# Writing out the loop over the middle images of an eight-image hybrid network kernel

## The chip, the cores and the metric

The kernel runs on one core of a Trainium2 chip. The metric is the device time of one execution in microseconds (us); the time of a kernel is the median of its runs. Five engines work side by side, each with its own instruction stream: PE (TensorE, matrix products; its weight loads are shown as PEld), DVE (VectorE), ACT (ScalarE), POOL (GpSimd, which here issues gathers) and SP (SyncE, which here issues all other DMAs). They meet only at semaphores.

## The reference

Input x is 8 images of 32 x 32 positions with 128 channels, in float32. Every image goes through six residual steps:

```
x = x + deformable_conv(group_norm(x))        # 9 taps, 4 gathered corners each, 27 offset/mask channels
x = x + ranked(corr(group_norm(x)))           # 1024 x 1024 correlation, every row sorted, 128 ranks kept
t = tokens(x)                                 # 1024 tokens of 128 channels
t = t + window_attention(layer_norm(t))       # windows of 4, 16 and 32 keys
t = t + moe1(layer_norm(t))                   # 8 experts, the best 2 kept, GELU
t = t + state_space(layer_norm(t))            # convolution of 4, 8 heads, scan over the tokens, gated
t = t + moe2(layer_norm(t))                   # 8 experts of 341 hidden units, the best 2 kept, SiLU gate
```

Images do not depend on each other.

## The kernel before

Work is staged by image. "F" is the first part of an image (group norm, offsets, gathers, deformable convolution, correlation), "S" the sort on DVE, "C" attention, first experts and state-space step, "M" the second experts. C and M work on halves of 512 tokens. The program is a pipeline over bodies, and body i holds F of image i+1, S of image i, C of the second half of image i-1 and of the first half of image i, and M of image i-1. There are ten bodies, i from -1 to 8. Bodies -1, 0, 7 and 8 lack parts; bodies 1 to 6 are full and alike.

Within a body each engine has one order, a string of letters written out by hand (`ORDER`, for instance `DVE_full`), one letter for each step that a generator of F, S, C or M hands over. `weave` (L1720) reads the string and emits the steps. All full bodies use the same strings.

Synchronization is by semaphores that only count up. The value that a wait asks for is worked out by `img` (L338) and `unit` (L342) from the body number i, the half and a step within the half. `Chain` (L350) is DVE's own link: each operation counts a semaphore up, and `wait` (L359, the wait itself on L360) holds the next dependent one until it has. Other waits that the prediction speaks of: L1711 and L1712, where DVE waits for ACT and PE ahead of a product of the second experts (L1713), and L1474, where DVE waits ahead of the state-space step's `dtx` (L1476) for ACT's `dtr` (L1404).

`run` (L1735) emits the bodies for ACT, DVE, POOL and PE. Bodies -1, 0, 1, 7 and 8 are called with a Python number, so each of their waits holds a constant. Bodies 2 to 6 are one loop of the engine (L1740, five passes): there i is a register, every wait value that depends on i is worked out by register instructions, and at the end of a pass the engine compares and branches back. SP has its own copy (L1760 to L1787): bodies -1, 0 and 1, a loop over 2 to 5 (L1781, four passes), then bodies 6, 7 and 8 written out. SP also takes i into two DMA addresses: the load of the next image (L486) and the store of a half of the result (L1573). Each engine loops for itself; there is no barrier at the end of a pass.

A full body ends on DVE with the ranked sum `tc` of the image's second half (L936), and the next body starts with the statistics `mst` (L959).

Of the kernel before, what the change touches and what calls it, by code (L numbers as in the profile page):

```python
# [146 lines left out]
def build(nc, A, IMGS=IMAGES):  # L147
# [3 lines left out]
    with ctx:  # L151
# [261 lines left out]
        def sp_zero_quads(sp):  # L413

            sp.wait_ge(prep, 1)
            flat = quads.rearrange("a b -> (a b)").rearrange("(p n) -> p n", p=P)
            n = flat.shape[1]
            step = UT * TOK
            za = srt_a[:].rearrange("p a b -> p (a b)")
            for o in range(0, n, step):  # L420
                w = min(step, n - o)
                sp.dma_start(flat[:, o:o + w], za[:, 0:w]).then_inc(loaded, 16)
                n_loads[0] += 1
# [42 lines left out]
        def others_prep(eng):  # L466
            eng.wait_ge(early, 16 * 2)
            eng.wait_ge(loaded, 16 * n_loads[0])
            eng.wait_ge(prep, 5)
# [13 lines left out]
        def sp_x(sp, i):  # L483
            sp.wait_ge(sem["conv"], img("conv", i, 0))
            settle(sp)
            sp.dma_start(x_tok[:], A["x"][bass.ds(i, 1)].rearrange("a (t r) w c -> (a r w) t c", t=NT)).then_inc(sem["x_in"], 16)  # L486

        def sp_F(sp, i):
            q = quads.rearrange("(y x) (s c) -> y x s c", x=CELL, c=C)
            for t in range(NT):  # L490
                if t % 4 == 0:
                    sp.wait_ge(sem["xn_tok"], img("xn_tok", i, t // 4 + 1))
                    settle(sp)
                if t == 0:
                    sp.wait_ge(sem["gath0"], img("gath0", i, 0))
                    settle(sp)
                    sp.wait_ge(sem["gath1"], img("gath1", i, 0))
                    settle(sp)
                for dy in range(2):
                    for dx in range(2):  # L500
                        there = q[ROWS * t + 1 - dy:ROWS * t + 1 - dy + ROWS, 1 - dx:1 - dx + WIDTH, 2 * dy + dx]
                        sp.dma_start(there, xn_tok[:, t]).then_inc(sem["quad_out"], 16)
                if t % 4 == 3:
                    yield
# [1215 lines left out]
        def weave(eng, name, kind, gens):  # L1720

            for letter in ORDER[name + kind]:
                next(gens[letter])
            for gen in gens.values():
                assert next(gen, "end") == "end"
# [5 lines left out]
        def kind_of(first, sort, second):  # L1731
            return {(1, 0, 0): "_fill", (1, 1, 0): "_early", (1, 1, 1): "_full", (0, 1, 1): "_late", (0, 0, 1): "_drain"}[
                (int(first), int(sort), int(second))]

        def run(eng, body, start=None):  # L1735

            body(-1, True, False, False)
            body(0, True, True, False)
            body(1, True, True, True)
            with eng.Fori(2, IMGS - 1) as i:  # L1740
                body(i, True, True, True)
            body(IMGS - 1, False, True, True)
            body(IMGS, False, False, True)

        def second_of(make, eng, i, sort, second):

            if second and sort:
                return both(make(eng, i - 1, 1), make(eng, i, 0))
            if second:
                return make(eng, i - 1, 1)  # L1750
            if sort:
                return make(eng, i, 0)
            return both()

        def experts_of(make, eng, i, second):
            return both(make(eng, i - 1, 0), make(eng, i - 1, 1)) if second else both()
# [3 lines left out]
        @block.sync  # L1760
        def _(sp):
            sp_x(sp, 0)
            sp_load(sp)
            sp_zero_quads(sp)
            others_prep(sp)

            def body(i, first, sort, second, more=True):
                weave(sp, "SP", kind_of(first, sort, second),
                      dict(F=sp_first(sp, i, first, more), C=second_of(sp_C, sp, i, sort, second), M=experts_of(sp_M, sp, i, second)))

            def sp_first(sp, i, first, more):
                if first:
                    yield from sp_F(sp, i + 1)
                    if more:
                        sp_x(sp, i + 2)
                    yield

            body(-1, True, False, False)
            body(0, True, True, False)
            body(1, True, True, True)  # L1780
            with sp.Fori(2, IMGS - 2) as i:  # L1781
                body(i, True, True, True)
            body(IMGS - 2, True, True, True, False)
            body(IMGS - 1, False, True, True)
            body(IMGS, False, False, True)
            for h in range(2):
                sp.wait_ge(sem["out%d" % h], 16 * IMGS)  # L1787

        @block.scalar
        def _(act):  # L1790
            act.wait_ge(prep, 1)

            def body(i, first, sort, second):
                weave(act, "ACT", kind_of(first, sort, second),
                      dict(F=act_F(act, i, sort, first), C=second_of(act_C, act, i, sort, second), M=experts_of(act_M, act, i, second)))

            run(act, body)

        @block.vector
        def _(dve):  # L1800
            dve_prep(dve)

            def body(i, first, sort, second):
                weave(dve, "DVE", kind_of(first, sort, second),
                      dict(F=dve_pre(dve, i + 1) if first else both(),
                           S=both(dve_S(dve, i, 0), dve_S(dve, i, 1)) if sort else both(),
                           C=second_of(dve_C, dve, i, sort, second), M=experts_of(dve_M, dve, i, second)))

            run(dve, body)

        @block.gpsimd
        def _(pool):
            others_prep(pool)

            def body(i, first, sort, second):
                if first:
                    for _ in pool_F(pool, i + 1):
                        pass

            run(pool, body)  # L1820
# [63 lines left out]
```

## Time and profile before

| | |
|---|---|
| time, median of 3 runs | 4934.46 us (4929.53 to 4936.54) |
| the profiled execution's own time | 4926.88 us |
| its span, first to last instruction of the program | 4925.1 us |
| DVE busy | 4278.7 us, 87% |
| PE busy | 3975.1 us, 81% |
| ACT busy | 2954.3 us, 60% |
| POOL busy | 894.7 us, 18% |
| mean granted clock of PE | 0.893 |

The profile gives for each engine when an operation ran, how long, and what ended the idle time before it. Instructions of an engine's sequencer (register arithmetic, branches, semaphore waits) are not counted as busy; they are listed under the engine's name with a q (DVEq, ACTq, PEldq for PE's). "issue" as the end of an idle time means that the profile shows nothing that the engine waited for. The numbers of the body ends used below are the starts of DVE's `tc` (L936) of the second halves: 732.5, 1282.7, 1836.0, 2392.3, 2948.9, 3505.3 and 4064.4 us, the ends of bodies 0 to 6.

### The profile page before, as it was taken

The page shows a single profiled execution, that of the slowest core. Times are in us where ns is not written, and L with a number is a line of the kernel's source. Part 1 is how long each engine was busy: PE and PEld are TensorE (multiplying, and loading weights), DVE is VectorE, ACT ScalarE, POOL GpSimd, SP SyncE. Part 2 cuts the span into 40 slices and gives each one's busy share as a digit, 9 for nine tenths or more (in the row PEclk, how much of TensorE's full clock was granted, in tenths as well). Part 3 has the DMA queues.
Part 4 walks back from the last instruction along what each step waited for, and adds up shares of the span by engine and source line. Part 5 has one row for each costly group of instructions (what it writes and reads, how often), then busy time and mean ns, then how long its engine had stood idle before and what let it go on. Part 6 is the DMA issues. An engine that isn't in the chain of part 4 may idle for free.

```text
span 4925.1 us, 59870 instructions
## 1 busy us (share of the span) xinstructions
PE 3975.1 (81%) x19410; PEld 2674.8 (54%) x19410; DVE 4278.7 (87%) x5380; ACT 2954.3 (60%) x7241; POOL 894.7 (18%) x580
## 2 busy tenths in 40 slices
PE   5747748989798988989798988989798987767587
PEld 3616424667456654567456654566456653545354
DVE  1098999999999999999999999999999999999521
ACT  4526526687467846687467846687467855555452
POOL 2317000242005300242005300242005210000000
PEclk8878869999899988999799988999799988978798
DMA  4314100232013210232013210232013210010001
GB/s 131 98 35 124 35 0 18 75 101 69 5 43 110 79 36 18 75 102 68 7 43 110 79 36 18 67 104 67 13 43 109 71 40 13 22 29 27 10 22 39
DMA packets 226079, 269.71 MB, mean 55 GB/s; under 512 B 26831, under 2 KB 188506, under 8 KB 225626
## 3 DMA queue, kind: packets, MB, share of 16 engines
q0 software_dynamic: 46080, 151.03, 10.6%
q1 hardware_dynamic: 179674, 114.65, 7.9%
q8 instruction: 167, 2.74, 0.2%
q14 instruction: 158, 1.29, 0.1%
HBM read 242.25 MB, written 23.34 MB: 54 GB/s over the span
## 4 chain that ended last, share of the span: by engine, by line
PE 38%; DVE 33%; issue 12%; ACT 9%; DMA 4%; POOL 3%; SPq 1%; DVEq 0%; another core or an unknown queue 0%; ACTq 0%; POOLq 0%
PE bank L597 6%; PE bank L1633 4%; PE bank L1628 4%; PE bank L1613 3%; PE bank L1298 3%; POOL gath L759 3%; DMA gath<-quads,idx 3%; DVE srt_b L873 2%; DVE srt_b L881 2%; DVE srt_a L796 2%; DVE srt_b L796 2%; PE bank L569 2%; PE bank L1225 2%; PE bank L1218 2%; DVE srt_a L893 2%
## 5 line engine op out<-in xcount | busy, mean ns | idle before, releaser
L759 POOL DMA_INDIRECT gath<-quads,idx x576 | 894.5, 1553 | 3083.4 <-DVE idx L722 2005.3
L597 PE MATMUL bank<-diag,gath 128*128 128x128 f32 x4608 | 612.4, 295 | 167.6 <-DMA gath<-quads,idx 166.8
L639 ACT ACTIVATE diag<-ident,w 128x128 f32<-128x128 f32 x2304 | 704.6, 393 | 20.3 <-DVE w L737 20.2
L597 PEld LDWEIGHTS bank<-diag,gath 128*128 128x128 f32 x4608 | 591.3, 210 | 203.1 <-DMA gath<-quads,idx 126.9
L1613 PEld LDWEIGHTS bank<-e2w,act 128*128 128x128 f32 (+1 forms) x3072 | 409.8, 198 | 161.7 <-issue 157.3
L1628 PE MATMUL bank<-mu_t,e2w 128*128 128x512 f32 (+1 forms) x768 | 424.0, 635 | 86.4 <-DMA e2w<-moe_w_t 39.9
L1633 PE MATMUL bank<-gated_u,e2w 128*128 128x512 f32 (+1 forms) x768 | 426.1, 638 | 34.2 <-DVE act L1713 31.9
L1713 DVE TENSOR_TENSOR act<-act,bank 128x512 f32<-128x512 f32 (+1 forms) x384 | 261.3, 680 | 180.0 <-PE bank L1633 159.5
L1613 PE MATMUL bank<-e2w,act 128*128 128x128 f32 (+1 forms) x3072 | 415.0, 282 | 1.6 <-DVE act L1713 1.6
L873 DVE TENSOR_TENSOR srt_b<-srt_a 128x1024 f32<-128x1024 f32 x192 | 351.3, 1830 | 1.2
L881 DVE TENSOR_TENSOR srt_b<-srt_a 128x1024 f32<-128x1024 f32 x192 | 351.0, 1828 | 0.0
L1681 ACT ACTIVATE act<-bank 128x512 f32<-128x512 f32 (+1 forms) x384 | 227.7, 593 | 201.5 <-PE bank L1628 198.8
L1681 ACT ACT_TABLE_LOAD x199 | 255.3, 1283 | 11.9 <-PE bank L1628 8.8
L672 ACT ACTIVATE cols<-bank 128x384 f32<-128x384 f32 x192 | 93.0, 484 | 245.1 <-PE bank L597 235.7
L1633 PEld LDWEIGHTS bank<-gated_u,e2w 128*128 128x128 f32 (+1 forms) x768 | 131.3, 188 | 186.7 <-issue 140.0
L794 DVE TENSOR_TENSOR srt_b<-srt_a 128x2048 f32<-128x2048 f32 x96 | 219.6, 2287 | 1.4
L794 DVE TENSOR_TENSOR srt_a<-srt_b 128x2048 f32<-128x2048 f32 x96 | 219.5, 2286 | 0.9
L796 DVE TENSOR_TENSOR srt_a<-srt_b 128x2048 f32<-128x2048 f32 x96 | 219.2, 2284 | 0.0
L796 DVE TENSOR_TENSOR srt_b<-srt_a 128x2048 f32<-128x2048 f32 x96 | 219.2, 2283 | 0.0
L901 DVE TENSOR_TENSOR srt_a<-srt_b 128x2016 f32<-128x2016 f32 (+1 forms) x96 | 211.8, 2206 | 0.9
L903 DVE TENSOR_TENSOR srt_a<-srt_b 128x2016 f32<-128x2016 f32 (+1 forms) x96 | 211.7, 2205 | 0.0
L1628 PEld LDWEIGHTS bank<-mu_t,e2w 128*128 128x128 f32 (+1 forms) x768 | 122.1, 188 | 148.3 <-issue 62.1
(348 smaller groups left out, 8161.5 us busy)
## 6 DMA issues: line engine op xcount, KB each, us to landing
e2w<-moe_w_t SPq DMA_DIRECT2D x256, 170.5 KB
quads<-xn_tok SPq DMA_DIRECT2D x256, 64.0 KB
e1w<-L_ffn_w SPq DMA_DIRECT2D x256, 64.0 KB, 1.9
e2w<-moe_w_t SPq DMA_DIRECT2D x256, 64.0 KB
gath<-quads,idx POOLq DMA_INDIRECT x576
e2w<-moe_w_t SPq DMA_DIRECT2D x128, 42.5 KB
x_tok<-x SPq DMA_DIRECT2D x8, 512.0 KB, 4.1
out<-tm SPq DMA_DIRECT2D x16, 256.0 KB, 2.3
```

The lines of the kernel that those rows point to most:

```text
L597: ins = T.matmul(FB[q % 2][:, k * P:(k + 1) * P], gath[:, g % 2, k, s * C:(s + 1) * C], diag[:, g % 2, 4 * k + s], start=(s == 0), stop=(s ...
L639: ins = SC.activation(diag[:, g % 2, n], ident[:], ACT.Copy, scale=w[:, n:n + 1])
L759: pool.indirect_dma_start(gath[:, g % 2, k], None, quads, bass.IndirectOffsetOnAxis(idx[:, TG * g + k:TG * g + k + 1], 0)).then_inc(sem["g ...
L794: V.tensor_tensor(dst[:, :, 0:size // 2], lo, hi, ALU.max)
L796: return V.tensor_tensor(dst[:, :, size // 2:size], lo, hi, ALU.min)
L873: V.tensor_tensor(out_lo, lo, hi, ALU.max)
L881: link.put(V.tensor_tensor(out_hi, lo, hi, ALU.min))
L1613: ins = T.matmul(MB[2][:, t * P:(t + 1) * P], act2[0:m, n % ACT2_SLOTS, t * P:(t + 1) * P], e2w[0:m, e % 2, W2 + k * C:W2 + (k + 1) * C], ...
L1628: T.matmul(MB[r % 2][0:m, :], e2w[:, e % 2, k * P:k * P + m], mu_t[:], start=True, stop=True).then_inc(sem["m_ps"], 1)
L1633: T.matmul(MB[r % 2][0:m, :], e2w[:, e % 2, W3 + k * P:W3 + k * P + m], gated_u[:], start=True, stop=True).then_inc(sem["m_ps"], 1)
L1681: SC.activation(act2[0:m, n % ACT2_SLOTS], MB[r % 2][0:m, :], ACT.Silu).then_inc(sem["m_sb"], 1)
L1713: V.tensor_tensor(act2[0:m, n % ACT2_SLOTS], act2[0:m, n % ACT2_SLOTS], MB[r % 2][0:m, :], ALU.mult).then_inc(sem["hh"], 1)
```

## The change

The two engine loops become Python loops. Bodies 2 to 6 (on SP 2 to 5) are then emitted one after the other with a number for i, as body 1 is already. The orders, the operations, the buffers and the semaphores stay. What goes are the register instructions for wait values and addresses and the compare-and-branch at the end of each pass; what comes is four more copies of the body's instructions on each of ACT, DVE, POOL and PE, and three more on SP.

```diff
--- before.py
+++ after.py
@@ -1737,7 +1737,7 @@
             body(-1, True, False, False)
             body(0, True, True, False)
             body(1, True, True, True)
-            with eng.Fori(2, IMGS - 1) as i:
+            for i in range(2, IMGS - 1):
                 body(i, True, True, True)
             body(IMGS - 1, False, True, True)
             body(IMGS, False, False, True)
@@ -1778,7 +1778,7 @@
             body(-1, True, False, False)
             body(0, True, True, False)
             body(1, True, True, True)
-            with sp.Fori(2, IMGS - 2) as i:
+            for i in range(2, IMGS - 2):
                 body(i, True, True, True)
             body(IMGS - 2, True, True, True, False)
             body(IMGS - 1, False, True, True)
```

## Rows read from the trace of the kernel before

**Rows 1.** The page: busy time, share of the span, instructions by engine.

```profile
PE 3975.1 (81%) x19410; PEld 2674.8 (54%) x19410; DVE 4278.7 (87%) x5380; ACT 2954.3 (60%) x7241; POOL 894.7 (18%) x580
```

**Rows 2.** Windows, bodies 1 to 6: length, then busy PE, PEld, DVE, ACT, POOL, clock, DMA.

```profile
732.50:1282.70 550.20, 482.46 (x2426) 326.11 (x2426) 531.01 (x672) 369.22 (x906) 118.95 (x72) 0.93 0.21 60
1282.70:1836.00 553.30, 483.43 (x2427) 327.30 (x2426) 533.46 (x671) 369.75 (x906) 120.74 (x72) 0.93 0.20 60
1836.00:2392.30 556.30, 484.69 (x2427) 328.10 (x2426) 533.44 (x672) 369.65 (x906) 118.92 (x72) 0.92 0.20 59
2392.30:2948.90 556.60, 485.97 (x2428) 326.70 (x2426) 533.20 (x672) 369.26 (x906) 116.86 (x72) 0.92 0.20 59
2948.90:3505.30 556.40, 485.55 (x2427) 326.63 (x2426) 533.15 (x672) 369.20 (x906) 117.26 (x72) 0.92 0.20 59
3505.30:4064.40 559.10, 484.32 (x2427) 327.25 (x2426) 533.63 (x671) 369.50 (x906) 120.29 (x72) 0.92 0.20 58
```

**Rows 3.** Lines L1740 and L1781: durations ns min/median/max, first and last start.

```profile
L1740 PEldq COMPARE_BRANCH  x5: 83/3490/3642, 1830.8 to 4059.5; - x5
...
L1740 ACTq COMPARE_BRANCH  x1: 45/45/45, 1833.7 to 1833.7; - x1
...
L1740 DVEq COMPARE_BRANCH  x1: 63/63/63, 1836.1 to 1836.1; - x1
L1740 ACTq FUSED_REGOPS  x1: 41/41/41, 1836.4 to 1836.4; - x1
L1740 DVEq FUSED_REGOPS  x1: 74/74/74, 1839.2 to 1839.2; - x1
...
L1781 SPq COMPARE_BRANCH  x4: 40/45/55, 1777.3 to 3445.0; - x4
```

**Rows 4.** DVE's timeline at two body starts; line L959's idle time, all.

```profile
1283.28 0.67 DVE L959 BATCH_NORM_STATS2 mst<-tm 128x6 f32<-128x128 f32 x3
...
1836.02 0.69 DVE L936 TENSOR_TENSOR tc<-x_tok,srt_a 128x512 f32<-128x512 f32 x1
1839.29 0.29 DVE L959 BATCH_NORM_STATS2 mst<-tm 128x6 f32<-128x128 f32 x1 [2.58 <-issue]
...
  issue: 9.8, 4
```

**Rows 5.** Register instructions of three DVE wait lines, body 3.

```profile
L360 DVEq ALU_OP  x263: 40/40/47, 1840.2 to 2390.8; - x132
...
L1711 DVEq ALU_OP  x47: 40/40/40, 1890.7 to 2313.7; - x47
...
L1712 DVEq ALU_OP  x47: 40/40/40, 1891.6 to 2313.8; - x47
```

**Rows 6.** DVE's waits, total us, times, longest: bodies 1, 5, 6 in turn.

```profile
DVE dtx L1476 <- ACT dtr L1404: 4.0, 2, 2.3
DVE act L1713 <- PE bank L1633: 3.7, 2, 3.5
...
DVE dtx L1476 <- ACT dtr L1404: 5.5, 2, 3.8
...
DVE act L1713 <- PE bank L1633: 4.9, 4, 2.2
```

**Rows 7.** DMA queues of instructions: packets, MB, share; body 1, then body 3.

```profile
q8 instruction: 20, 0.33, 0.3%
q14 instruction: 16, 0.13, 0.1%
...
q8 instruction: 22, 0.36, 0.3%
q14 instruction: 22, 0.18, 0.1%
```

**Rows 8.** Timeline of ACT and DVE inside body 1.

```profile
1025.91 0.60 ACT L1681 ACTIVATE act<-bank 128x512 f32<-128x512 f32 x1
1026.54 0.69 DVE L1713 TENSOR_TENSOR act<-act,bank 128x512 f32<-128x512 f32 x1 [2.18 <-issue]
```

## The prediction

> **What bounds the kernel now.** I read the page's busy shares first [rows 1]: DVE is busy for 87% of the span, PE for 81%. An average over stages says little, so next I cut the span at the ends of the bodies and asked for the busy time of each engine in bodies 1 to 6 [rows 2]. There DVE is busy for 531 to 534 us of 550 to 559 us, over 95%, and PE for 482 to 486 us. DVE sets the length of a full body: what delays DVE's next instruction costs nearly its own length, and what delays another engine costs only where DVE then waits for it.
>
> The same table holds the comparison that this prediction rests on. Body 1 is already written out, with a constant in each wait; bodies 2 to 6 do the same 672 DVE operations inside the loop. Body 1 takes 550.2 us, the looped ones 553.3, 556.3, 556.6, 556.4 and 559.1 us: longer by 3.1, 6.1, 6.4, 6.2 and 8.9 us, 30.7 us together. The rest of the views serve to tell which part of this belongs to the loop and which to chance.
>
> DVE's busy time is what both sides share least ambiguously. It is 531.01 us in body 1 and 533.15 to 533.63 us in the looped ones [rows 2], so 2.45, 2.43, 2.19, 2.14 and 2.62 us more, 11.8 us together. Length less busy time is DVE's idle time: 19.2 us in body 1, then 19.8, 22.9, 23.4, 23.25 and 25.5 us, or 18.9 us more over the five.
>
> **The change part by part.** *Branch back.* At the end of body 2 DVE's branch starts at 1836.1 us, and the first instruction behind it, the setting up of the next pass's registers, at 1839.2 us [rows 3]. DVE's last operation of the body starts at 1836.02 us and lasts 0.69 us, the next starts at 1839.29 us after 2.58 us of idle time that no semaphore explains [rows 4]. Between bodies 1 and 2, which no branch parts, the same operation starts at 1283.28 us, 0.6 us after the body's end at 1282.7 us, with no idle time marked [rows 4]. There are four passes that branch back, and the four unexplained gaps at this line sum to 9.8 us [rows 4]. All of it is DVE's, on the path, and goes: 9.8 us. The other engines' branches add nothing to it. ACT stands from 1833.7 to 1836.4 us [rows 3], while it has to wait for DVE's operation of 1836.02 us anyway; PE's branch takes up to 3.6 us from 1830.8 us on and is over before DVE moves again. SP's branch takes 45 ns [rows 3]. Should DVE come back sooner, PE and ACT are no longer stopped either, so nothing late is uncovered there; body 1's passage into body 2 is exactly the passage that the change makes of the other four.
>
> Here the Trainium skill speaks against most of this term. Its page "Advanced Engine Details and Errata", section "Control Flow Timing", gives a compare-and-branch about 108 ns. By that figure four branches would be worth 0.4 us, my estimate from that page, and the sum below would be 18.2 us. The branch instruction's own record agrees in size, 63 ns on DVE, but the gap behind it, 2.58 us, does not [rows 3, 4]; the measurement decides.
>
> *Register arithmetic.* In a looped body three wait lines alone make DVE's sequencer run 263, 47 and 47 register instructions of 40 ns [rows 5], 14.3 us. Bounds for what this costs: 0 if all of it runs beside the operation before, and 14.3 us a body, 71 us for five, if none does. The operation before usually lasts longer than the few register instructions ahead of the next, so I expect the low end; the busy times say how low. The same operations cover 2.1 to 2.6 us more in every looped body, since a successor that is issued later overlaps its predecessor's tail less. That difference repeats in five bodies within 0.5 us, so I take all of it as the loop's: 11.8 us.
>
> *Waits for engines that have register arithmetic too.* The rest of the idle time is 18.9 - 9.8 = 9.1 us over five bodies. Part of it is ACT and PE being late by their own register instructions: DVE waits 4.0 us for `dtr` in body 1 and 5.5 us in body 5 [rows 6]. Part is chance: at L1713 DVE waits for PE 3.7 us in body 1 and 4.9 us in body 6 [rows 6], and body 6 alone holds 2.7 us more than body 5. Bounds: 0 and 9.1 us. I take two thirds, 6 us, nearer to the upper end because the wait for `dtr` has a cause that repeats.
>
> *Added code.* Four more copies of the body have to be brought in. Body 1 brought in 20 and 16 packets of instructions, 0.46 MB; body 3, inside the loop, 22 and 22, 0.54 MB [rows 7]. A pass therefore fetches its code anew already, and more of it. Cost of the longer program: 0 as the value, with the bounds under the rivals.
>
> *SP's addresses.* The image load and the stores take constants. SP issues them far ahead or at the end of M, off DVE's path; 0 us, and if that cover were gone, some register instructions of the 40 ns kind per image, under 1 us in all, as an estimate from the row of DVE.
>
> Sum: 9.8 + 11.8 + 6 = 27.6, say 28 us off. The profiled execution took 4926.9 us and would take 4899 us. It is 7.6 us under the median of the runs, so against the median I expect 4934.5 - 28 = 4906.5 us.
>
> **The rivals.** *Only the branches count.* The 2.4 us of busy time and the waits would be body 1's good fortune, and only the 9.8 us go: 4924.7 us against the median. For it: there is only one full body written out to compare with. Against: five looped bodies agree with each other on busy time and differ from the one.
>
> *Given back at PE.* DVE gets ready sooner, but the products of M set the pace of the middle of a body, and what DVE gains it waits at L1713. The time would be within 5 us of before, 4930 us. For it: DVE does wait there in each body I looked at [rows 6]. Against: body 1 has no more such waits than the looped bodies, and is short all the same.
>
> *Slower: written-out code starves DVE.* In straight code each new block of instructions must arrive before its first instruction is due. Place: DVE inside bodies 2 to 6, at the end of a block. Price: a wait like that behind the branch, 2.58 us [rows 4]. It decides from three such waits a body on, since 3 x 2.58 = 7.7 us exceeds the mean excess of 30.7 / 5 = 6.1 us. With four a body the loss is (4 x 2.58 - 6.1) x 5 = 21 us, 4955 us. For it: body 1 holds one idle time of 2.18 us on DVE that the profile calls "issue" [rows 8]. Against: ACT's operation on the same tile starts at 1025.91 us and runs 0.60 us, to 1026.51 us, and DVE's starts at 1026.54 us [rows 8], so DVE waited for ACT and not for code; body 1 shows no other. The Trainium skill, page "Runtime: NRT & Kernel Launch", section "Instruction fetch mechanics", says that crossing into a new block of code is mostly hidden, which that body bears out.
>
> *All of the register arithmetic counts.* 71 us for DVE and 9.8 us for branches: 4853 us. Body 1 against body 2, 3.1 us apart, excludes it nearly.
>
> **How the numbers follow.** The forecast gets 0.75, only branches 0.12, given back 0.07, slower 0.04, all of the arithmetic 0.02. This kernel's measurement tells about 0.2% from no change, 9.9 us. The branches alone come to just that, so I split that case, 0.07 faster and 0.05 the same. Faster: 0.75 + 0.02 + 0.07 = 0.84; same: 0.05 + 0.07 = 0.12; slower 0.04. The forecast's own range runs from 30.7 us off plus the 3.5 us by which medians may sit off (half of the shown spread), 4900 us, to the branches and busy time alone, 21.6 us off and 3.5 us on top, 4916 us. The stated range adds at the top the case of branches alone, 4925 us, and at the bottom the case that each of the five bodies also sheds 1.4 of the 3.7 us that body 1 waits at L1713 [rows 6], 7 us: 4893 us.
>
> **What would show it.** Right: on DVE no idle time ahead of L959 that is put to "issue"; no register instructions at L360, L1711 and L1712; DVE busy about 531 us in each of bodies 2 to 6; these bodies 549 to 553 us long, nearly alike; bodies -1, 0, 1, 7 and 8 as before. The branch term is wrong if gaps of over 2 us stay at the body starts, the busy term if DVE's bodies still hold 533 us, the wait term if the idle time in them stays over 21 us. The prediction as a whole is wrong if bodies 2 to 6 come out at 555 us or more, or if idle time of 2 us and more put to "issue" shows up inside them.

## The result and the profile after

The changed kernel takes 4911.65 us (median of 8 runs, 4906.83 to 4916.94); the kernel before, run beside it, 4933.61 us (8 runs, 4922.94 to 4936.54). The ratio is 0.9963 with a 95% interval of 0.9953 to 0.9973, so 13 to 23 us are saved; the two medians lie 22 us apart, near the upper end. A second timing of the same two kernels later gave 0.9947 (0.9932 to 0.9961). The whole first interval lies beyond the 0.2% that can be told from no change: the kernel became faster.

The profiled execution took 4910.64 us against 4926.88 us before, with a span of 4908.8 us. The page's line of busy times, which answers to [rows 1]:

```profile
PE 3958.7 (81%) x19410; PEld 2667.5 (54%) x19410; DVE 4267.6 (87%) x5380; ACT 2954.4 (60%) x7241; POOL 884.1 (18%) x580
```

The next view is the table of windows of the changed kernel, cut at the ends of bodies 0 to 7, with the columns of [rows 2]: length, then busy time of PE, PEld, DVE, ACT and POOL, clock, DMA.

```profile
733.80:1284.60 550.80, 480.10 (x2426) 325.00 (x2426) 531.00 (x671) 369.28 (x906) 118.15 (x72) 0.93 0.21 60
1284.60:1835.20 550.60, 479.54 (x2428) 323.27 (x2426) 530.98 (x672) 369.03 (x906) 115.32 (x72) 0.93 0.20 60
1835.20:2387.20 552.00, 483.81 (x2426) 328.32 (x2426) 531.02 (x672) 369.22 (x906) 116.77 (x72) 0.92 0.21 60
2387.20:2939.80 552.60, 482.28 (x2426) 326.57 (x2426) 531.17 (x671) 369.77 (x906) 119.37 (x72) 0.93 0.21 60
2939.80:3493.00 553.20, 484.89 (x2428) 328.69 (x2426) 531.46 (x671) 369.76 (x906) 117.31 (x72) 0.92 0.20 60
3493.00:4045.60 552.60, 480.79 (x2427) 325.69 (x2426) 531.40 (x672) 369.81 (x906) 119.72 (x72) 0.93 0.20 59
4045.60:4585.60 540.00, 369.32 (x1556) 228.67 (x1554) 522.60 (x638) 260.81 (x557) 0.00 (x0) 0.84 0.07 21
```

Bodies 2 to 6 take 2761.0 us together; before, 2781.7 us [rows 2], so 20.7 us went where the code changed. DVE's busy time fell to the 531 us of body 1 in all of them, 10.85 us less together. DVE's idle time fell from 114.8 to 105.0 us, 9.8 us. The span shrank by 16.3 us only, since parts that were not changed came out otherwise: body 7 took 4.1 us more, body 1 and the work ahead of it 1.9 us more, and what follows body 7 1.6 us less (20.7 - 4.1 - 1.9 + 1.6 = 16.3). The same stretch of body 7 in the kernel before, same columns:

```profile
4064.40:4600.30 535.90, 367.00 (x1556) 228.53 (x1554) 522.72 (x638) 260.67 (x557) 0.00 (x0) 0.83 0.07 21
```

The third view lists the idle time of DVE ahead of line L959, where the changed kernel answers to the last row of [rows 4]: who ended it, total us, times.

```profile
its engine sat idle before it (us, times) until:
  ACT tbu L1117: 8.2, 2
  ACT td L1259: 3.7, 5
```

The entry "issue: 9.8, 4" is gone. DVE's sequencer, at the wait line that answers to the first of [rows 5], now runs waits alone over the whole span, with no register instruction, and the code of body 3 came in with as many packets as that of body 1 in [rows 7]. The line's instructions (count, ns, first and last start), then the queues of instructions in body 3 (packets, MB, share):

```profile
L360 DVEq EVENT_SEMAPHORE  x112: 21/21/50, 55.4 to 4794.6; - x112
...
q8 instruction: 20, 0.33, 0.2%
q14 instruction: 16, 0.13, 0.1%
```

### The profile page after: what moved, and what is told of

Its sections match the earlier page's. It is cut to its first block, busy times and chain, and to the rows that moved or that the text cites. A ratio compares the mean times of both kernels' runs of the same rounds, so it can differ in the third digit from the quotient of the medians.

```text
span 4908.8 us, 56286 instructions
## 1 busy us (share of the span) xinstructions
PE 3958.7 (81%) x19410; PEld 2667.5 (54%) x19410; DVE 4267.6 (87%) x5380; ACT 2954.4 (60%) x7241; POOL 884.1 (18%) x580
## 4 chain that ended last, share of the span: by engine, by line
DVE 41%; PE 36%; ACT 9%; issue 6%; POOL 4%; DMA 4%; SPq 1%; DVEq 0%; POOLq 0%; ACTq 0%
PE bank L597 5%; POOL gath L759 4%; PE bank L1298 3%; PE bank L1633 3%; PE bank L1628 3%; DMA gath<-quads,idx 3%; PE bank L1613 3%; DVE srt_b L794 3%; DVE srt_b L881 3%; DVE srt_b L796 3%; DVE srt_a L893 2%; DVE srt_b L873 2%; DVE srt_a L794 2%; DVE srt_a L796 2%; PE bank L569 2%
## 5 line engine op out<-in xcount | busy, mean ns | idle before, releaser
L759 POOL DMA_INDIRECT gath<-quads,idx x576 | 883.9, 1535 | 3075.4 <-DVE idx L722 1990.3
L1713 DVE TENSOR_TENSOR act<-act,bank 128x512 f32<-128x512 f32 (+1 forms) x384 | 261.0, 680 | 183.6 <-PE bank L1633 160.8
```

Source lines behind the costliest of these rows:

```text
L759: pool.indirect_dma_start(gath[:, g % 2, k], None, quads, bass.IndirectOffsetOnAxis(idx[:, TG * g + k:TG * g + k + 1], 0)).then_inc(sem["g ...
L1713: V.tensor_tensor(act2[0:m, n % ACT2_SLOTS], act2[0:m, n % ACT2_SLOTS], MB[r % 2][0:m, :], ALU.mult).then_inc(sem["hh"], 1)
```

## The experiments

Theory A was the prediction's: the gap behind DVE's branch is the time in which the code behind it comes in, register arithmetic costs DVE a further 11 us of overlap, and the other engines' loops cost next to nothing. Its rivals differ by run. The code shown is the part of each edit that matters. Ratios are to runs of the kernel before on the same chip.

### The loop with its branch announced

```diff
-            with eng.Fori(2, IMGS - 1) as i:
+            with nc.Fori(2, IMGS - 1, engines=bass.OrderedEngineSet([eng.engine]), hint_back_edge=True) as i:
```

Theory A (the gap behind DVE's branch is the coming in of the code, 9.8 us in all, and register arithmetic is a separate 11 us of lost overlap): no idle time of 2 us put to issue ahead of L959, bodies 3 to 6 about 2.5 us shorter than before, DVE busy still 533 us a body, time about 10 us under the kernel before, 4924 us. Theory B (the gap has another cause, say the setting up of registers for the pass): the gaps of 2.3 to 2.6 us stay and the time stays at 4934 us.

Measured: 4923.64 us against 4935.83 us, ratio 0.9978 (0.9969 to 0.9987). DVE's timeline at the passage from body 2 to 3 (start, us, operation, idle time before), the branch of PE over all passes (ns, as in [rows 3]), and the windows of bodies 3 to 6:

```profile
1839.64 0.69 DVE L936 TENSOR_TENSOR tc<-x_tok,srt_a 128x512 f32<-128x512 f32 x1
1840.50 0.87 DVE L959 BATCH_NORM_STATS2 mst<-tm 128x6 f32<-128x128 f32 x4 [0.17 <-issue]
...
L1740 PEldq COMPARE_BRANCH  x5: 88/362/403, 1834.5 to 4052.7; - x5
...
1839.60:2392.80 553.20, 481.86 (x2427) 326.04 (x2426) 533.60 (x673) 369.54 (x906) 120.36 (x72) 0.93 0.21 60
2392.80:2946.70 553.90, 479.98 (x2427) 323.58 (x2426) 533.44 (x672) 369.22 (x906) 116.40 (x72) 0.93 0.20 60
2946.70:3499.20 552.50, 479.24 (x2426) 322.26 (x2426) 533.45 (x672) 368.99 (x906) 119.22 (x72) 0.94 0.21 60
3499.20:4057.50 558.30, 481.54 (x2425) 324.55 (x2426) 533.62 (x672) 369.46 (x906) 120.38 (x72) 0.93 0.20 58
```

The loop, its branch and its register set-up are all still there, and DVE's gap fell from 2.58 to 0.17 us, PE's branch from 3490 to 362 ns. Announcing the branch removes the wait, as it should if the wait was for code. Busy time stays at 533.5 us. Bodies 2 to 6 sum to 2771.7 us, 10.0 us under the kernel before, though not evenly: bodies 3 to 5 are 2.7 to 3.9 us shorter, body 6 only 0.8 us, since it idles 24.7 us, most of it in waits for other engines. Theory A holds on both counts, and theory B, that setting up registers takes the time, falls.

### Written out, with register arithmetic kept

```diff
-            with eng.Fori(2, IMGS - 1) as i:
-                body(i, True, True, True)
+            regs = nc.alloc_registers("body", engines=bass.OrderedEngineSet([eng.engine]))
+            for k in range(2, IMGS - 1):
+                nc.regs_mov(regs, k)
+                body(nc.snap(regs, min_val=2, max_val=IMGS - 2), True, True, True)
```

and the same on SP.

> Bodies 2 to 6 written out, but the body number is put into a register ahead of each, so that every wait value is still worked out by register instructions: no branch, all of the arithmetic, and a longer code. Theory A (the arithmetic costs DVE 2.0 to 2.5 us of lost overlap a body, 11 us in all): DVE busy 533 us a body, bodies of 553 to 556 us, time about 10 us under the kernel before and 11 us over the one written out with constants, 4923 us. Theory B (the arithmetic is hidden, body 1's shorter busy time had another cause): busy 531 us, time as with constants, 4912 us. Theory C (more code costs): idle time put to issue inside the bodies, time over 4930 us.

Measured: 4926.56 us against 4935.83 us, ratio 0.9982 (0.9971 to 0.9993). Windows of bodies 2 and 3:

```profile
1295.40:1850.60 555.20, 479.27 (x2426) 324.16 (x2426) 533.61 (x671) 369.17 (x906) 120.85 (x72) 0.94 0.20 59
1850.60:2404.30 553.70, 481.17 (x2427) 323.60 (x2426) 533.21 (x672) 369.18 (x906) 119.22 (x72) 0.93 0.21 60
```

There is no branch, and busy time is that of the looped bodies, 533 us, not the 531 us of the same code with constants. So the 2 us of busy time a body belong to the register instructions and not to the loop. Bodies 2 to 6 sum to 2770.7 us, 9.7 us more than with constants.

The trace of the kernel before shows where the busy time comes from. One line of 24 short operations, in body 1 and then in body 2 (busy us, mean ns of one, idle us before):

```profile
L967 DVE BATCH_NORM_AGGREGATE lnmv<-lnst 128x2 f32<-128x6 f32 x24 | 2.3, 159 | 0.0
...
L967 DVE BATCH_NORM_AGGREGATE lnmv<-lnst 128x2 f32<-128x6 f32 x24 | 2.8, 165 | 0.0
```

The 24 operations would take 3.8 us one behind the other (24 x 159 ns), and cover 2.3 us in body 1 because each starts before the last has ended; with registers they cover 2.8 us. Added up over all of DVE's operations, from their starts and ends, one runs into the next for 42.7 us in body 1 and for 40.8 us a body, on average, in bodies 2 to 6, while their durations sum to 573.7 and 574.2 us. So 1.9 of the 2.4 us are lost overlap, as the prediction said, and 0.5 us are slightly longer operations.

The code is longer than in the changed kernel, and still no gap put to "issue" stands ahead of L959. One idle time of 2.1 us put to "issue" does stand inside body 3, ahead of L1713; it ends with ACT's operation on the same tile, as the one of [rows 8] does, and is no wait for code. Theory C falls too.

### Only DVE written out, and all but DVE

```diff
-            with eng.Fori(2, IMGS - 1) as i:
-                body(i, True, True, True)
+            if name in ("DVE",):
+                for i in range(2, IMGS - 1):
+                    body(i, True, True, True)
+            else:
+                with eng.Fori(2, IMGS - 1) as i:
+                    body(i, True, True, True)
```

In the second run the tuple is `("ACT", "POOL", "PE")`, and SP's loop is written out.

> Only DVE's loop is written out; ACT, PE, POOL and SP keep theirs with branches and register arithmetic. Theory A (the whole gain is DVE's own): 4912 to 4914 us, DVE busy 531 us in bodies 2 to 6, no gap put to issue at L959, bodies of 551 to 553 us, although ACT and PE still stand 2.7 and 3.6 us at the end of each pass. Theory B (ACT and PE give part of the gain, by waits of DVE for them): 4918 to 4925 us, and the waits at L1476 and L1713 or at the start of the body grow by 1 to 2 us a body.

> ACT, PE, POOL and SP written out, DVE keeps its loop. Theory A (the whole gain is DVE's own): within 4 us of the kernel before, 4930 to 4934 us, with the gaps at L959 and DVE busy 533 us as before. Theory B (ACT and PE give part of it): 4920 to 4927 us.

Measured: DVE alone 4917.08 us, ratio 0.9960 (0.9944 to 0.9975); all but DVE 4930.97 us, ratio 0.9991 (0.9979 to 1.0002), not told from no change. Windows of body 5, first with DVE alone written out, then with all but DVE; then the idle time ahead of L959 in the latter, and last the packets of instructions that came in there between DVE's branch at the end of body 2 and L959, 1839.8 to 1842.5 us (packets, MB, share).

```profile
2952.40:3505.00 552.60, 482.48 (x2427) 326.63 (x2426) 531.31 (x671) 369.37 (x906) 116.28 (x72) 0.93 0.21 60
...
2951.70:3507.90 556.20, 484.23 (x2426) 327.56 (x2426) 533.42 (x671) 369.87 (x906) 118.65 (x72) 0.92 0.20 59
...
  issue: 9.3, 4
...
q14 instruction: 1, 0.01, 0.8%
```

With DVE alone bodies 2 to 6 sum to 2761.5 us, as short as in the changed kernel (2761.0 us), though PE, ACT, POOL and SP loop as before. With all but DVE they sum to 2779.1 us, 2.6 us under the kernel before. The gain is DVE's own: these sums and the busy times say so, as the time of 4917.08 us lies between what the two theories of that run named.

In the second run DVE alone branches back, and one packet of instructions comes in while it stands still. Between bodies 1 and 2 of the same run, which no branch parts, none does (1279.5 to 1289.5 us). This shows directly what the gap is: DVE waits for the code behind its branch.

### Short loops behind the bodies

```diff
             for i in range(2, IMGS - 1):
                 body(i, True, True, True)
+                if name == "DVE" and i < IMGS - 2:
+                    with eng.Fori(0, 2):
+                        settle(eng)
```

> The changed kernel, and on DVE behind bodies 2 to 5 a loop of two passes that holds nothing but one count of a semaphore: four branches back, each to an instruction a few places earlier. Theory A (it is not the branch that costs, but the coming in of code that lies a whole body back): at most 0.5 us between the end of a body and L959, no idle time of 2 us there, bodies as in the changed kernel. Theory B (any branch back empties DVE's stream): 2.3 to 2.6 us of idle time put to issue at each of the four places, 10 us in all.

A single run took 4914.55 us. The branches of the short loops, and DVE's timeline at the end of body 2:

```profile
L1743 DVEq COMPARE_BRANCH  x8: 50/53/63, 1843.0 to 3500.7; - x8
...
1842.74 0.69 DVE L936 TENSOR_TENSOR tc<-x_tok,srt_a 128x512 f32<-128x512 f32 x1
1843.53 0.68 DVE L959 BATCH_NORM_STATS2 mst<-tm 128x6 f32<-128x128 f32 x3
```

A branch back over a few instructions leaves at most 0.1 us of idle time: L959 starts 0.79 us behind L936, against 3.27 us behind the long branch [rows 4]. The branch itself is cheap; what costs is the coming in of code that is no longer at hand. This is what the Trainium skill's page "Runtime: NRT & Kernel Launch", section "Instruction fetch mechanics", says of taken branches whose target must be fetched, and the traces agree: 2.58 us behind the far branch, 0.1 us behind the near one, 0.17 us behind the announced one.

### Both kernels once more

> The changed kernel once more, for its spread. Theory A (a written-out body always has 531 us of busy time on DVE, and idle time that moves by chance from 19 to 22 us): busy 530.9 to 531.5 us in bodies 1 to 6, idle 18.8 to 22.1 us, so body 1's 19.2 us in the kernel before was at the short end. Theory B (bodies 2 to 6 have a lasting reason to idle 2 us more than body 1): body 1 again a good 1 us under the mean of the others.

> The kernel before once more, for its spread. Theory A: DVE busy 533 us in bodies 2 to 6 and 531 us in body 1; gaps of 2.3 to 2.6 us at the start of bodies 3 to 6; idle time of bodies 2 to 6 without these gaps 19 to 22 us, as in the changed kernel; the last body's 559 us of the first profile not repeated. Theory B (the loop also makes DVE wait longer for ACT and PE): idle time without the gaps over 22 us in most bodies.

Single runs, 4903.56 us and 4947.82 us. DVE's windows of body 1 and body 6, of the changed kernel and then of the kernel before:

```profile
740.30:1291.30 551.00, 482.20 (x2426) 324.96 (x2426) 530.99 (x672) 369.40 (x906) 116.50 (x72) 0.93 0.21 60
3497.70:4049.60 551.90, 482.37 (x2426) 326.95 (x2426) 531.24 (x672) 369.36 (x906) 119.39 (x72) 0.93 0.20 59
...
743.20:1294.30 551.10, 478.79 (x2426) 324.00 (x2426) 531.35 (x672) 369.28 (x906) 121.20 (x72) 0.93 0.21 60
3523.10:4080.90 557.80, 482.18 (x2429) 324.17 (x2427) 533.42 (x672) 369.22 (x906) 118.76 (x72) 0.93 0.20 58
```

Busy times repeat within 0.6 us: 531 us with constants, 533 us with registers, in each profile of the two kernels. Idle time does not. Bodies 2 to 6 idle 102.2 us in this profile of the changed kernel and 99.8 us in a third, later one, against 105.0 us in the first. The kernel before idles 119.2 us here, 109.3 us without its 9.9 us of gaps, against 105.0 us without them in the first profile. The two first profiles thus show no difference beside the gaps; over two profiles of before and three of after it is 107.2 - 102.3 = 4.9 us, with a spread as large. Theory A of both runs holds better, if not whole: body 1 is not a good 1 us under the others here (551.0 against 551.7 us), and in this profile of before two of the five bodies idle over 22 us without their gaps (22.6 and 23.3 us), not most of them.

The other runs with DVE's order unchanged widen the comparison to ten profiles. Where ACT and PE work out their waits by registers, DVE idles 104.0 to 109.3 us in bodies 2 to 6 without the gaps, 105.4 us on average over five profiles; where theirs are constants, 99.8 to 105.0 us, 102.9 us on average over five. The 2.5 us between them are half of the spread on either side. The wait for `dtr`, on which the prediction rested its term, did not fall at all: 26.5 us over bodies 2 to 6 in the first profile of before, 27.4 us in that of the changed kernel. One smaller wait does follow the register arithmetic, that for ACT ahead of `rms` (L1546): 2.4 to 7.2 us over bodies 2 to 6 in the four profiles with registers on DVE and ACT, 0.5 and 0.8 us with registers on one of them, 0 in the four with constants on both. The largest is that of this profile of before (total us, times, longest):

```profile
DVE rms L1546 <- ACT rms L1457: 7.2, 5, 1.5
```

This second profile of the changed kernel also holds, in body 3, what the prediction named as a sign of being wrong: 2.1 us of idle time inside a body that are put to "issue". ACT's and DVE's rows there:

```profile
2136.95 0.60 ACT L1681 ACTIVATE act<-bank 128x512 f32<-128x512 f32 x1
...
2137.58 0.69 DVE L1713 TENSOR_TENSOR act<-act,bank 128x512 f32<-128x512 f32 x1 [2.08 <-issue]
```

ACT's operation on the same tile ends at 2137.55 us and DVE's starts at 2137.58 us, just as in [rows 8]. DVE waited for ACT, and code was not late. The same happens once in the run with the announced branch, in the one with registers kept and in the one with DVE alone written out.

### Steps of DVE put later

DVE idles 20 us in a written-out body, 3.8 us of it ahead of the first `dtx` (L1476). Two runs used that to ask whether DVE's freed time shortens a body.

```diff
     DVE_full=(
-        "MCMSSCSSMSSSSMSSCCMSSCCMSSMSSMSSSCSSCMSSMSSCMCSSSCMCSSCMCSSMSSSSSSSMSSSSSSSSCMFFCMSSFSSSFSSSSCSS"
+        "MCMSSCSSMSSSSMSSCCMSSCCMSSMSSMSSSCSSCMSSMSSCMCSSSCMCSSCMCSSMSSSSSSSMSSSSSSSSCMFFCMSSFSSSFSSSSSSC"
```

> The changed kernel with one step of DVE's full order moved: the first state-space step dtx, ahead of which DVE waits 3.8 us for ACT in each body, goes two sort steps of 4.5 us later. Theory A (DVE sets the length of a body, so what it saves shortens the body): the wait at L1476 falls under 0.5 us in the first half of each body, bodies 2 to 3.5 us shorter, 549 us, time 12 to 20 us under the changed kernel. Theory B (ACT and PE set the middle of a body, and DVE's freed time comes back as waits): the waits at L1539, L1546 and L1713 grow by what L1476 gave up, time within 4 us of the changed kernel.

Measured: 4913.67 us, ratio 0.9950 (0.9932 to 0.9968). DVE's waits in body 4 (total us, times, longest), of the changed kernel and of this run:

```profile
DVE dtx L1476 <- ACT dtr L1404: 5.6, 2, 3.9
DVE act L1713 <- PE bank L1633: 4.4, 4, 2.1
...
DVE arena L1539 <- PE bank L1361: 1.5, 1, 1.5
...
DVE act L1713 <- PE bank L1633: 5.5, 5, 2.1
...
DVE arena L1480 <- ACT arena L1401: 2.1, 1, 2.1
DVE arena L1539 <- PE bank L1361: 1.9, 1, 1.9
DVE dtx L1476 <- ACT dtr L1404: 1.6, 1, 1.6
```

The first wait at L1476 is gone (one is left, that of the second half), 4.0 us, and 2.1 us came back at L1480, 1.1 us at L1713 and 0.4 us at L1539. Bodies 2 to 6 sum to 2761.0 us, as in the changed kernel. The next run moves the step at L1480 too, on top of the first edit:

```diff
-        "CMSSCMSSCMCSSCCSSSCMSSCMCSSSSCMSSCCSSMFSSCCMFSSFFSSSCCMFSSCSSMCSSMSSCMSSSSMSSMSSMMSSMSSSSMSSMSSM"
+        "MSSCCMSSCMCSSCCSSSCMSSCMCSSSSCMSSCCSSMFSSCCMFSSFFSSSCCMFSSCSSMCSSMSSCMSSSSMSSMSSMMSSMSSSSMSSMSSM"
```

> As the run before with dtx two sort steps later, and the next state-space step, ysd (L1480), two sort steps later as well, since DVE's freed time came back there as 2.1 us of waiting for ACT. Theory A (DVE sets the length of a body as soon as the step no longer stands at the head of its queue): no wait over 0.5 us at L1476 and L1480 in the first half, idle time of a body 17 to 19 us, bodies of 548 to 550 us, time 8 to 18 us under the changed kernel. Theory B (the products of the second experts and the state-space chain on PE and ACT set the middle of a body): idle time 19.5 to 22 us as before, moved to L1713 and L1539; time within 4 us of the changed kernel.

> The changed kernel once more, timed beside the run of this call and on the same chip. Both theories: 16 to 24 us under the kernel before, ratio 0.995 to 0.997.

Measured on one chip: 4910.38 us with both steps later, ratio 0.9957 (0.9941 to 0.9973), and 4910.23 us for the changed kernel, ratio 0.9947 (0.9932 to 0.9961). DVE's waits in body 4 with both steps later:

```profile
DVE act L1713 <- PE bank L1633: 8.8, 5, 4.4
DVE act L1713 <- ACT act L1681: 2.4, 2, 2.1
DVE dtx L1476 <- ACT dtr L1404: 1.7, 1, 1.7
```

The first wait at L1476 and the one at L1480 are gone, and 4.4 us stand in one piece ahead of L1713, where DVE waits for PE. Theory B holds: in this part of a body DVE's time given free ahead of a wait returns at the next. Neither order beats the changed kernel.

## Why the prediction was right, and what it missed

**Branch back, 9.8 us: measured 9.8 us.** The four gaps are gone from the changed kernel, the announced branch and the packet that comes in behind the branch show that they were waits for code, and the short loops that the branch as such is not what costs. Weighed against it stood a figure of the Trainium skill, page "Advanced Engine Details and Errata", section "Control Flow Timing": about 108 ns for a compare-and-branch, by which this term would have been 0.4 us. The near branches of the short loops take 50 to 63 ns, about half of that figure; the far one's 2.58 us is the wait for code. ACT's and PE's stops cost nothing, as forecast: with DVE alone written out they remain (PE's branch still takes 3467 ns at the median), and bodies 2 to 6 are as short.

**Register arithmetic, 11.8 us of DVE's busy time: measured 10.85 us**, and 11.4 us over all profiles of the two kernels. The kernel with registers and no branch shows the cause, and the overlaps in the trace show the mechanism, with 1.9 of 2.4 us a body.

**Waits for other engines, 6 us: measured 0 in the pair of profiles** (105.0 us of idle time without the gaps in both), 4.9 us over five profiles and 2.5 us over ten, about the spread or less. This is the term of the sum that was mis-sized, and the cause named for it failed: the wait for `dtr` was to shrink because it "has a cause that repeats", and it stayed, 26.5 us before and 27.4 us after. What part of the 2.5 us is the loop's stays open; the wait for `rms` is the only one seen to follow the registers. The prediction took body 1 of one profile as the measure of a written-out body, in idle time as in busy time. For busy time that was sound. In idle time body 1's 19.2 us was at the short end of what moves from run to run: in the nine other profiles whose body 1 has the same code and orders (the runs with steps put later leave it out), it is 18.8 to 21.7 us. The 8.9 us of body 6 over body 1 did not repeat either: they were 6.7 us in the second profile of the kernel before, where body 5 is the longest. By the test that the prediction set, idle time over 21 us, the wait term failed in three of the five bodies (21.43, 21.74 and 21.20 us).

**Added code, 0 us: held.** Body 3 fetches as body 1 does, and the one idle time of 2 us put to "issue" in the bodies of the changed kernel, in its second profile, is a wait for ACT. The rival that written-out code starves DVE fell with it. **SP's addresses, 0 us,** were not tried by themselves; they are part of the 2.6 us of the run with all but DVE written out.

**Unchanged parts as before** failed by size: body 7 took 540.0 us against 535.9 us. It is the same code in every kernel here, and took 532.5 us in the second profile of the changed kernel, 543.4 us in the run with the announced branch. So the two profiles differ by 16.3 us, the changed bodies by 20.7 us, which is the branches and the busy time with nothing for the waits (9.8 + 10.85), and the medians by 22 us, against 28 us forecast. The 4911.65 us lie 5 us over the 4906.5 us forecast and inside its own range of 4900 to 4916 us; what came is that range's upper case, the branches and busy time alone. Bodies of 549 to 553 us were named and 550.6 to 553.2 us came. Of the rivals, only-the-branches fell with the busy time; the giving back at PE did not take this gain (DVE's waits for PE at L1713 went from 23.4 to 20.7 us over bodies 2 to 6), but took that of the moved steps.

## What to carry to other kernels

A body of the same code outside the loop is a good measure for what the loop costs, provided that only what repeats is read from it: busy time on the engine that sets the pace, and gaps that no semaphore explains. Waits between engines move by 2 us and more from body to body and want several bodies or profiles before a price is put on them. A gap put to "issue" is not yet a wait for code: the row of the engine that makes the input shows whether it ended just then. Where the code of a loop is too long to write out, announcing the branch back keeps it and returns about half of the gain here (10.0 of the 20.7 us in bodies 2 to 6).

## What the runs showed of the hardware that was not expected

Executions differ by up to 11 us before body 1 begins, in code that no kernel here changes. In body 0 PE waits for the gathers of the next image either 32.7 to 34.4 us (five of the twelve profiles) or 39.1 to 39.8 us (seven). PE's waits from 380 to 600 us, in the first profile of the kernel before and in its second:

```profile
PE bank L597 <- DMA gath<-quads,idx: 33.4, 15, 3.8
...
PE bank L597 <- DMA gath<-quads,idx: 39.4, 14, 5.7
```

Body 0 ends at 732.5 us in the one and at 743.2 us in the other. The five profiles with the short waits have it end at 732.5 to 734.7 us, the seven others at 739.8 to 743.5 us, and the changed kernel shows both cases (733.8 and 740.3 us). The first profiles of both kernels were of the short kind. This may be part of why that of the kernel before lay 7.6 us under its median, but that is not shown, as the kind of the other runs is not known. What makes the gathers slower there was not tried.
